# A point-cloud block on eight cores: three filler products a step in the first layer, and the weighing after both halves of the convolution

## What was changed

The first layer gets three filler products in each step from its fifth to its twenty-second, just ahead of the first half of the convolution, into the convolution's own bank, which that half then starts anew. In both layers the second half of the convolution follows the first at once, and the weighing comes after both.

```diff
+KEEP_UP = (3, 0)
...
                         if base + t >= 1:
                             pe.wait_ge(convolved_moved, base + t)
+                        if len(WARM_UP_LAYER[L]) <= t + 2 < ALL_STEPS:
+                            dense(conv_ps[:, 0, :], KEEP_UP[L])
...
                     if 2 <= t <= ALL_STEPS + 1:
                         conv(t - 2, par, b, 0)
+                        conv(t - 2, par, b, 1)
                     if 1 <= t <= ALL_STEPS:
                         weigh(t - 1, 1 - par)
-                    if 2 <= t <= ALL_STEPS + 1:
-                        conv(t - 2, par, b, 1)
```

## The computation

```python
def _get_graph_features(feats, inds_list, perm, W_lin, b_lin, k=K):
    ...
    x16 = x.astype(jnp.float16).astype(jnp.float32)
    qh = x16.reshape(B * N, k, nheads, headdim)
    scores = jnp.einsum('bihd,bjhd->bhij', qh, qh) / np.float32(np.sqrt(headdim))
    attn = jax.nn.softmax(scores, axis=-1)
    out = jnp.einsum('bhij,bjhd->bihd', attn, qh).reshape(B * N, k, total)
    fused = out @ W_lin.T + b_lin
...
g1 = _get_graph_features(f0, inds_list, perm1, W_lin1, b_lin1)
h1 = jnp.einsum('oc,bnkc->bonk', W_conv1, g1)
h1 = _lrelu(_instance_norm(h1, (2, 3)))
feats1 = h1.max(axis=-1)
```

## The kernel as it stood

| | |
|---|---|
| time, median of 3 runs | 439.82 us (437.68 to 440.46) |
| the profiled execution | 437.68 us, span 435.6 us (core 1) |
| spans of the 8 cores | 423.4 to 435.6 us |
| mean granted TensorE clock of the cores | 0.838 to 0.871 |
| TensorE, VectorE, ScalarE, GpSimd busy | 81%, 70%, 45%, 40% |

### One profiled run, no edit

The page is one execution under the profiler, slowest core; times in us unless marked ns, Lnnn a source line. Parts: engine busy times, 40 slices in busy tenths (PEclk is TensorE's granted clock), DMA queues, the critical chain, the costliest instruction groups (busy, mean ns, idle before and its releaser), DMA issues.

```text
span 435.6 us, 19047 instructions; the slowest of 8 cores (423.4 to 435.6 us)
## 1 busy us (share of the span) xinstructions
PE 353.3 (81%) x8499; PEld 210.0 (48%) x8499; DVE 302.9 (70%) x881; ACT 197.3 (45%) x416; POOL 175.9 (40%) x203
## 2 busy tenths in 40 slices
PE   0041069979899999999698497999999999998996
PEld 0031055845556565654495343555555453434443
DVE  5989888468988998878404425669998855646254
ACT  2135434236565666564314233457767651115242
POOL 6048040089776777600005844548786200102000
PEclk9999996999755555558899877569999869999999
DMA  5100041470000000000227993000000000005030
GB/s 125 64 35 2 2 102 32 83 206 5 5 5 6 3 5 5 5 3 4 50 50 255 302 315 103 3 3 5 5 5 3 29 3 2 1 0 194 2 96 8
DMA packets 15441, 23.17 MB, mean 53 GB/s; under 512 B 4128, under 2 KB 7680, under 8 KB 15360
## 3 DMA queue, kind: packets, MB, share of 16 engines
q1 hardware_dynamic: 13552, 20.60, 16.5%
q10 hardware_dynamic: 1808, 1.35, 1.2%
HBM read 19.77 MB, written 0.08 MB: 46 GB/s over the span
## 4 chain that ended last, share of the span: by engine, by line
PE 70%; DVE 19%; issue 5%; ACT 2%; DMA 2%; POOL 1%; SPq 0%; DVEq 0%; POOLq 0%
PE conv_ps L1000 21%; PE turned_ps L943 9%; PE scores_ps L927 6%; PE weighed_ps L972 6%; PE weighed_ps L890 5%; PE conv_ps L879 5%; PE weighed_ps L1098 3%; PE conv_ps L1014 2%; PE scores_ps L917 2%; DVE w_qkv L1344 2%; PE turned_ps L1098 2%; PE turned_ps L879 1%; DVE w_qkv L1342 1%; DMA work<-key_scratch 1%; PE scores_ps L879 1%
## 5 line engine op out<-in xcount | busy, mean ns | idle before, releaser
L491 POOL TENSOR_TENSOR work<-work 128x480 f16<-128x480 f32 (+1 forms) x88 | 94.1, 1090 | 129.7 <-DVE work L1478 73.4
L1000 PE MATMUL conv_ps<-work,w_nb 128*64 128x240 f32 (+3 forms) x264 | 99.2, 630 | 0.0
L701 ACT ACTIVATE work<-weighed_ps 128x480 f32<-128x480 f32 (+1 forms) x88 | 45.1, 565 | 44.0 <-PE weighed_ps L972 44.0
L651 ACT ACTIVATE work<-turned_ps 128x1024 f16<-128x1024 f16 (+1 forms) x44 | 44.5, 1012 | 33.8 <-PE turned_ps L943 33.8
L943 PE MATMUL turned_ps<-ident,work 64*128 64x64 f16 x704 | 44.7, 214 | 6.0 <-issue 6.0
L1580 DVE TENSOR_REDUCE mx<-scores_ps 128x16 f32<-128x192 f32 (+1 forms) x44 | 15.6, 355 | 41.6 <-PE scores_ps L927 41.4
L1591 DVE TENSOR_TENSOR work<-work 128x256 f16<-128x256 f32 (+1 forms) x44 | 41.8, 950 | 2.6 <-ACT work L668 2.6
L495 POOL TENSOR_TENSOR work<-work 128x384 f16<-128x384 f32 (+1 forms) x44 | 41.2, 936 | 0.0
L972 PEld LDWEIGHTS weighed_ps<-work 30*128 30x128 f16 x2784 | 25.2, 96 | 31.3 <-issue 29.5
L927 PE MATMUL scores_ps<-work 64*32 64x12 f16 x2816 | 33.8, 169 | 6.8 <-issue 6.8
L927 PEld LDWEIGHTS scores_ps<-work 64*32 64x32 f16 x2816 | 25.0, 95 | 24.4 <-issue 20.6
(11 more groups left out here) (273 smaller groups left out, 551.4 us busy)
## 6 DMA issues: line engine op xcount, KB each, us to landing
w_qkv<-w_q SPq DMA_DIRECT2D x2, 2048.0 KB, 18.1
marks_area<-w_o SPq DMA_DIRECT2D x2, 2048.0 KB, 23.8
work<-key_scratch SPq DMA_DIRECT2D x4, 512.0 KB, 5.5
work<-feats SPq DMA_DIRECT2D x32, 64.0 KB, 2.4
w_up_area<-w_a SPq DMA_DIRECT2D x1, 2048.0 KB, 11.1
w_qkv<-w_a SPq DMA_DIRECT2D x1, 2048.0 KB, 8.9
w_qkv<-w_k SPq DMA_DIRECT2D x1, 1024.0 KB, 5.6
w_qkv<-w_v SPq DMA_DIRECT2D x1, 1024.0 KB, 8.1
```

The lines of the kernel that those rows point to most:

```text
L491: pool.tensor_tensor(over(G["d"][:, slot, g, 32 * first:], [[32, n], [K, GROUP], [1, K]]), over(G["sorted_t"][:, 0, g, at:], [[GROUP, n], ...
L651: act.activation(G["dt"][:, t % 3].rearrange("p a c -> p (a c)")[:, 0:n], turned_ps[:, 0, :].bitcast(F16)[:, 0:n], ACT.Copy).then_inc(turn ...
L701: ins = act.activation(over(G["u"][:, par, q, :], [[ROWS, STRIPS], [ROWS * STRIPS, tiles(t)], [1, ROWS]]), over(weighed_ps[:, 0, ROWS * TI ...
L1000: ins = pe.matmul(conv_ps[rows, 0, 0:n * K], w_nb[:, L, half, 0:OUT_CH[L]], G["u"][:, par, half, u0:u0 + n * K], start=half == 0, stop=hal ...
```

## Measured

Slower: a run takes 1.8% more time than it did.

The change made the kernel slower: the ratio to the kernel before is 1.0178, 95% interval 1.0133 to 1.0223. The medians of 20 runs each are 441.37 us after (437.46 to 451.75) and 439.7 us before (429.28 to 446.83). So it is the direction that is clear, and less so the size. In the profiled executions the mean span of the eight cores went from 430.2 to 435.0 us and that of the slowest from 435.6 to 439.1 us.

A forecast was written before the change was run, and what follows sets the result against it. With the clock up, VectorE was to bound the first layer's step at 4.4 us instead of TensorE's 4.83; 17 or 18 steps at 0.4 us give 7 to 8 us, second layer nothing: likeliest 431.5 us, range 425 to 449.

The forecast's parts named there:

- the fillers are then free, and 17 or 18 steps give 0.4 us each: First layer: with fillers TensorE needs about 4.2 us a step, under VectorE's 4.4; against 4.83 this gains 7 to 8 us.
- The 0.46 us of idle time: First layer, full-clock step: TensorE's idle time inside it, taken off 4.6 us to give about 4.2 us with fillers.
- Whether three fillers hold the clock: First layer's steps: the condition on which all rests; three fillers take 0.8 us at full clock.
- the case that the forecast put near 445 us: A clock that goes up and down would land the kernel near 445 us; no chance of its own given.
- The price at half clock: First layer: if the clock falls all the same, three fillers stand on the path, some 1.2 to 1.3 us a step.
- worst case: First layer: clock falls, fillers on the path in 18 steps, 22 us, so 462 us; slower by over 1% had chance 0.27.
- In the second layer that brings nothing: Second layer: weighing put last gains nothing, as VectorE is busy 9.51 of 10 us at full clock.

## Looking back

### Why the prediction was wrong

- **Main cause of the slower time.** Three fillers a step brought TensorE's full clock back for most of the first layer, and cost more than that clock gave. With the new order alone, without fillers, the kernel took 437.55 us, ratio 0.997; with the fillers as well it took 441.37 us, ratio 1.0178. From the fifth to the last step the first layer spent 72.0 us a core at half clock without them and 22.0 with them, and yet this stretch grew from 80.9 to 83.8 us (82.0 before). An even half-clock step of 4.83 us (4.6 in the new order) had become full-clock steps of 4.0 us, and the gain was lost to stalls of TensorE and to the half-clock steps behind them, now 6.0 us long: 17 steps of 4.0 us are 68, the stalls are 6.4, and 22.0 us at half clock cost a third of themselves, 7.3 (4.0 us of work taking 6.0), which makes 81.7 of the 83.8; the other 2.1 us are not accounted for. With both parts of the change in the first layer and the old order in the second the kernel still took 442.54 us, ratio 1.0148. The new order costs time as well, 3.2 us of a core's mean behind the first layer, but alone it did not make the slowest core slower. The stalls fall unevenly, so the cores' times for this stretch came to lie between 81.5 and 88.1 us where they had been within 1.1 us. Over the whole program the cores did not draw apart (spans of 423.4 to 435.6 us before, 429.0 to 439.1 after), so the loss is one of the cores in general and not of an unlucky slowest one.

- **The step that failed: "the fillers are then free, and 17 or 18 steps give 0.4 us each".** The forecast priced a full-clock step as one without stalls and multiplied it by all steps, a gain of 7 to 8 us in the first layer where the traces show a loss of 1.8. The forecast time lay 8.3 us under the kernel before, a little more than that sum. The step itself was even underrated: 4.0 us, not 4.4, as VectorE's work also got shorter (the subtraction for the low halves of the weights took 0.81 to 0.98 us in place of 1.17). The stalls were missed. The trace before already had one in the first layer at full clock, just ahead of the clock's fall (core 1; the fall is at 113.5 us):

```profile
112.42 0.27 PE L943 MATMUL turned_ps<-ident,work 64*128 64x64 f16 x4 [1.16 <-issue]
```

  All eight cores had it at the same product, 0.85 to 1.43 us long, and on each the clock fell within 3 us of its start. The 0.46 us of idle time that the forecast did count stand in the step ahead of it.

- **Whether three fillers hold the clock.** The forecast made all rest on this, and its sum took the clock as held in every step. No run shows that: time at half clock fell from 81.2 to 22.0 us a core in this stretch, and the clock went up and down, the case that the forecast put near 445 us without a sum. Over the eight cores the clock fell 28 times with three fillers a step and 28 times with six, each time within 4 us behind the start of a stall of 0.3 us or more. So between stalls three fillers do hold it. That a stall is what drops it is a coincidence in time, in 139 falls of 139 in the five kernels with three or six fillers, and not a stall added or taken away alone; in the whole change 18 of 33 stalls over 0.7 us were not followed by a fall within 5 us.

- **The price at half clock.** That fillers at half clock stand on the path was right. Its size was a little low: against the 4.6 us of a half-clock step in the same order without fillers, 6.0 us is 1.4, where the forecast had 1.2 to 1.3. Its worst case assumed them in all 18 steps; half clock was there for 22 us of 84.

- **"In the second layer that brings nothing".** This missed too: the new order costs time there. VectorE was the bound at 4.17 us a step, but the later weighing made a new chain: weighed sums out of PSUM, then the convolution's sums out, then the next convolution. It set 4.37 us, with TensorE idle for 0.28 us in each step. With ScalarE's move of the convolution's sums put between the two moves of the weighed sums the wait vanished and the plain step was 4.04 us. From the second layer's first maxima to the end the whole change took 194.7 us as a mean of the cores, 191.5 before and 191.9 with the old order in the second layer. That is 3.2 us, more than the 1.8 that the first layer lost as a whole, and the plain step is not most of it: 2.9 us of it lie behind the last scores, and what makes them is open. Each figure is of one execution, and with six fillers in the new order the same stretch took only 192.2 us. How much of it reaches the slowest core is open too. The order alone lengthened the mean span of the cores (431.2 us against 428.1), but not the measured time, and with the old order back in the second layer the time stayed at 442.54 us.

- **What the stalls are.** They stand at fixed counts of TensorE's instructions. Count the weight loads and products that the trace records for TensorE: in the whole change the large stalls of every core come after 2,747, 4,027, 5,307 and 6,587 of them, 1,280 apart, five times 256. In the eight kernels measured here, from the third step of the first layer to its last, there are 400 gaps of over 0.3 us that no wait explains, over all cores, and all 400 lie at a whole multiple of 256 behind the same count. It is the count and not the operation: with six fillers a step the stall after 4,027 stands in the scores, with three in the transposes. On the queue of kind "instruction" the trace shows 67 packets of 1.10 MB together, 16 KB each, about one every 4 us in this layer, and the 17,106 weight loads and products of TensorE are 66.8 times 256. The page "Runtime: NRT & Kernel Launch" of the Trainium skill (Instruction fetch mechanics) says that instructions come in blocks of 16 KiB, 256 of them, and that crossing a block is mostly hidden. The size and the count agree with the traces here. So these are, as far as counts can show it, crossings of such blocks, and they were not all hidden. Nor did all of them show: about 21 blocks begin in this stretch on a core, and some six left a gap with three fillers. The gaps grow with the pace: 0.3 us a core in the first layer at 4.83 us a step, 4.1 at 4.6 (the order alone), 4.0 at 4.63 (six fillers), 6.4 at 4.0. No run here moved the blocks or took the packets away, so why some blocks come late and others do not is open.

### What to carry to other kernels

An engine that keeps an even pace at half clock may be hiding stalls which show once the clock is up. Before pricing a step at the higher clock, look for gaps of 1 us and more in the few steps that already run at it, and ask what one such gap does to the clock. If the gaps lie a fixed count of the engine's instructions apart, filler instructions bring more of them and move them to other operations. Fillers have two prices, one while the clock holds and their full length when it does not, and a gain must pay for both: here three a step never did. When an operation is moved to the end of a step, follow who moves its result out, in the order of that engine's queue: a bank with one reader can make the new path even where the moved work itself was off it.

### What the runs showed of the hardware

- TensorE stops for up to 1.9 us at fixed places of a long unrolled program; one step before, the same instructions run through without a gap. In eight kernels all 400 such gaps of over 0.3 us in the first layer lay a multiple of 256 recorded weight loads and products apart. At 4.83 us a step they were 0.3 us a core, at 4.0 us a step 6.4.
- The granted clock took two levels in all these stretches, 1.00 and 0.50; the shares between, such as 0.66 or 0.92, are stretches that hold both. The Trainium skill's "TensorE: Matmul & The Clock Gate" (What's actually happening) tells of the same two, and the trace agrees.
- TensorE that the records show busy all the time can be granted half clock for some 80 us on end (in the kernel before, 10.00 of 10.00 us busy at 0.50 between 130 and 140 us). One filler a step took the half-clock time from 72.0 to 51.7 us, three to 22.0, six to 13.2.
- The granted clock can fall behind a stall of TensorE of under 2 us: with three or six fillers a step all 139 falls in the first layer's steps came within 4 us behind the start of one.
- VectorE's subtraction of the low halves is not fixed in time: in the first layer, on all cores, it took 0.42 us wherever GpSimd stood idle (41 times in the kernels before and after). Beside a running GpSimd instruction it took 1.17 us as a mean in the kernel before, at half clock, and 1.10 at half and 0.92 at full clock in the kernel after. Why it is shorter at full clock no run shows.
